# Final rows of a graph network made by GpSimd during the second node pass and scattered as groups are stored

**Trace summary.** One profiled execution on the slowest core, in us unless ns is written; L12 is line 12 of the kernel. 1 busy time (PEld: TensorE's weight loads), 2 busy tenths in 40 slices (PEclk: granted clock), 3 DMA queues, 4 the chain that ended last, 5 costly groups with the idle time before them and its releaser, 6 DMA issues.

```text
span 2152.7 us, 53890 instructions
## 1 busy us (share of the span) xinstructions
PE 1692.0 (79%) x14246; PEld 1444.6 (67%) x14344; DVE 1780.1 (83%) x7827; ACT 1529.4 (71%) x3485; POOL 1095.4 (51%) x1065
## 2 busy tenths in 40 slices
PE   5979999999999798888578777679997777787100
PEld 3657888888888677777466666568885777777100
DVE  5778999999999688888488888779987999999664
ACT  3757788878788577877566666579996999999100
POOL 3105654455545577787567777744430222122576
PEclk9989999999999899999798999989998999999655
DMA  4689666666666577777456666567785888888784
GB/s 143 239 202 217 239 235 232 230 241 244 232 234 210 148 157 160 164 158 156 78 106 120 122 119 118 102 205 248 246 218 189 290 287 291 287 288 288 261 279 148
DMA packets 206640, 437.75 MB, mean 203 GB/s; under 512 B 49624, under 2 KB 87900, under 8 KB 206570
## 3 DMA queue, kind: packets, MB, share of 16 engines
q1 hardware_dynamic: 137018, 361.19, 49.2%
q0 software_dynamic: 56448, 74.95, 19.1%
q10 hardware_dynamic: 13104, 0.81, 1.5%
HBM read 220.18 MB, written 219.18 MB: 204 GB/s over the span
## 4 chain that ended last, share of the span: by engine, by line
PE 37%; issue 15%; ACT 13%; DMA 12%; POOL 10%; DVE 9%; SPq 1%; DVEq 1%; ACTq 0%; POOLq 0%
PE bank L817 15%; ACT hb L1087 7%; PE bank L797 6%; POOL big L503 4%; DMA big<-x_tab,idx 3%; DVE st L1349 2%; POOL msg_tab L514 2%; PE bank L776 2%; POOL x_tab L514 2%; DMA big<-in_x_dram,idx 2%; DMA out_dram<-osb,idx 2%; ACT ht L1236 2%; PE bank L813 2%; PE bank L938 2%; PE bank L948 2%
## 5 line engine op out<-in xcount | busy, mean ns | idle before, releaser
L1349 DVE BATCH_NORM_STATS2 st<-big 128x6 f32<-128x256 f32 x882 | 314.9, 413 | 87.8 <-DMA big<-x_tab,idx 65.4
L817 PE MATMUL bank<-w_sb,ht 128*128 128x256 f32 x1568 | 371.6, 380 | 9.8 <-issue 7.7
L817 PEld LDWEIGHTS bank<-w_sb,ht 128*128 128x128 f32 x1568 | 299.9, 191 | 47.5
L797 PE MATMUL bank<-ident,hb 128*128 128x128 f32 x1568 | 211.1, 278 | 89.6 <-ACT hb L1087 75.7
L503 POOL DMA_INDIRECT big<-x_tab,idx x196 | 193.1, 985 | 144.4 <-issue 51.9
L469 POOL DMA_INDIRECT node_edge<-node_tab,idx x196 | 188.3, 961 | 138.9 <-issue 50.6
L797 PEld LDWEIGHTS bank<-ident,hb 128*128 128x128 f32 x1568 | 178.3, 142 | 119.2 <-issue 83.6
L563 POOL TENSOR_TENSOR big<-big,bias 128x256 f32<-128x256 f32 x98 | 72.0, 734 | 324.1 <-ACT hb L1087 285.4
L1048 ACT ACTIVATE hb<-big,rs 128x256 f32<-128x256 f32 x392 | 207.5, 590 | 21.1 <-DVE rs L1372 21.1
L1087 ACT ACTIVATE hb<-big,rs 128x256 f32<-128x256 f32 x392 | 213.5, 591 | 4.0 <-DVE rs L1372 3.9
L1031 ACT ACTIVATE sd<-mv,eps_col 128x4 f32<-128x4 f32 (+1 forms) x343 | 103.2, 301 | 154.1 <-DVE mv L1358 153.8
(11 more groups left out here) (248 smaller groups left out, 4360.2 us busy)
## 6 DMA issues: line engine op xcount, KB each, us to landing
big<-in_x_dram SPq DMA_DIRECT2D x97, 512.0 KB, 4.2
x_tab<-x1b SPq DMA_DIRECT2D x97, 512.0 KB, 2.9
big<-x_tab SPq DMA_DIRECT2D x97, 512.0 KB, 4.2
out_dram<-x1b SPq DMA_DIRECT2D x97, 512.0 KB, 2.9
x_odd<-x1b SPq DMA_DIRECT2D x48, 512.0 KB
big<-x_odd SPq DMA_DIRECT2D x48, 512.0 KB
msg_tab<-zeros SPq DMA_DIRECT2D x50, 256.0 KB, 2.2
tpw_tab<-tpb SPq DMA_DIRECT2D x49, 256.0 KB, 2.0
```

What stands on the lines that cost most here:

```text
L797: last = nc.tensor.transpose(bank[q][:, (2 * j + k) * P:(2 * j + k + 1) * P], hb[:, s.slot(2, 2), 2 * q + j, k * P:(k + 1) * P], ident[:])
L817: last = mm(y, ht[:, q, (2 * j + k) * P:(2 * j + k + 1) * P], w_sb[:, k, :], start=False, stop=(j == 1 and k == 1))
L1349: last = v.bn_stats(st[:, k, j, :], row)
```

**Old kernel.**

- median of three runs: 2157.86 us
- the profiled execution, time / span: 2154.57 / 2152.7 us
- busy in the span: PE, VectorE, ScalarE, GpSimd: 1692.0, 1780.1, 1529.4, 1095.4 us
- HBM read, written: 220.18, 219.18 MB
- mean granted clock of PE: 0.931

**Task.**

```python
h = relu(layernorm(x));  x = x + gcn(src, dst, h, W, b)
h = relu(layernorm(x))                     # h0 = h[:, :64], h1 = h[:, 64:] as (64, 3)
up0, up1 = h0 @ W_up0, einsum(h1, W_up1)
tpw = mlp(edge_attr_16)                    # four weights of 64 per edge
m0, m1 = tensor_product(tpw, up0[src], up1[src], edge_attr_4)
A0, A1 = segment_sum(m0, dst) @ W_lin0, einsum(segment_sum(m1, dst), W_lin1)
sc0, sc1 = h0 @ Wsc0, einsum(h1, Wsc1)
vv = sum(A1 * A1, -1)
B0, B1 = polynomials of A0 and vv, with A1
o0, o1 = B0 @ WB0 + sc0, einsum(B1, WB1) + sc1
n0 = (o0 - mean(o0)) * rsqrt(var(o0) + eps) * gamma0 + beta0
n1 = o1 * rsqrt(mean(sum(o1 * o1, -1) / 3) + eps) * gamma1
out = x + concat(n0, n1)
```

**Modification.**

`o` stays on chip in `o_rows`, 100,352 bytes in each of 128 partitions, laid over buffers that are not used any more from the third edge pass on (`under` places them). `edge_o` is gone, with its stores and reloads; ScalarE writes squares and `o` to separate tiles. From the second node pass's ninth group on, SyncE reloads one step of `edge_x` for each group, and GpSimd makes the final rows in place. `bias` is split in three bf16 parts and added by PE, one matmul for each half group, and GpSimd's add on `x1` is gone. A short chain finds for each step the last group that one of its nodes lies in; GpSimd scatters a step once so many groups have landed.

```diff
-        edge_o = dram("edge_o", [S, P, 2 * D])
+        o_rows = sb("o_rows", [P, S, 2, D])
 ...
+            def rows_step(s):
+                one = Chain(pool, f["scaled"], 1, s.at())
+                landed(pool, f_in, s)
+                x1, o, scaled = f_x[:, s.slot(0, 4)], o_rows[:, s.k], squares[:, s.slot(0, 2)]
+                g.tensor_tensor(x1[:, :, 0:C], x1[:, :, 0:C], bias[:].unsqueeze(1).to_broadcast([P, 2, C]), ALU.add)
+                one(g.tensor_tensor(scaled, o, scale[:].rearrange("p k c -> p (k c)").unsqueeze(1).to_broadcast([P, 2, D]),
+                                    ALU.mult))
+                g.tensor_tensor(o[:, :, 0:C], scaled[:, :, 0:C], x1[:, :, 0:C], ALU.add)
+                by_channel = [rows[:, :, C:D].rearrange("p i (x c) -> p i c x", x=3) for rows in (scaled, x1)]
+                g.tensor_tensor(o[:, :, C:D].rearrange("p i (c x) -> p i c x", x=3), by_channel[0], by_channel[1],
+                                ALU.add).then_inc(f["rows"].sem, 1)
+
+            run_written_out(S, 0, rows_step)
+            pool.wait_ge(f["rows"].sem, S)
+            pool.wait_ge(thr["first"].sem, 1)
 
             def f_step(s):
-                done(pool, f["rows"], s, 0)
-                if s.k == 0:
-                    all_landed(pool, y_out, G)
+                n = pool.value_load(stores_first[0:1, s.k:s.k + 1], min_val=1, max_val=G)
+                pool.wait_ge(f["stored"].sem, n)
+                settle(pool)
                 for i in range(2):
                     t = 2 * s.k + i
-                    pool.indirect_dma_start(out, rows_of(idx3[:, 0, t:t + 1]), f_rows[s.slot(0, 4)][:, i, :],
+                    pool.indirect_dma_start(out, rows_of(idx3[:, 0, t:t + 1]), o_rows[:, s.k, i, :],
                                             None, bounds_check=N - 1, oob_is_err=False
 ...
@@ SyncE, p2_step
-                if s.k == G:
-                    all_landed(sp, eo_out, S)
-                    for k in range(4):
-                        f_load(Step(0, k, k, S, 4))
+                if XS <= s.k < XS + S:
+                    f_load(Step((s.k - XS) // 4, (s.k - XS) % 4, s.k - XS, S, 4))
 ...
+                if s.live(8):
+                    landed(sp, y_out, s, 8)
+                    sp.sem_inc(f["stored"].sem, 1)
 
             def f_load(s):
                 a = s.slot(0, 4)
+                if s.k == 0:
+                    sp.wait_ge(e3["summed"].sem, S)
                 done(sp, f["rows"], s, 4)
-                for to, table in ((f_o, edge_o), (f_x, edge_x)):
-                    sp.dma_start(to[:, a].rearrange("p a d -> p (a d)"), table[s.at()]).then_inc(f_in[a].sem, 16)
+                sp.dma_start(f_x[:, a].rearrange("p a d -> p (a d)"), edge_x[s.at()]).then_inc(f_in[a].sem, 16)
@@ PE, ahead of e3_step; and p2_step
+            pe.wait_ge(thr["chain"].sem, 5)
+            mm(bank[5][0:S, 0:P], last_group[:], ident[:], start=True, stop=True).then_inc(thr["spread"].sem, 1)
+            pe.wait_ge(thr["of_step"].sem, 2)
+            mm(bank[5][0:1, 0:S], last_of_step[:, 1:2], ident[0:S, 0:S], start=True, stop=True
+               ).then_inc(thr["row"].sem, 1)
 ...
+                        mm(bank[2 + q][:].rearrange("p (j d) -> p j d", j=2)[:, :, 0:P], ones_bf[:],
+                           bias3[:].rearrange("p j d -> p (j d)"), start=True, stop=False)
 ...
@@ ScalarE, e3_step
-                    landed(act, eo_out, s, 7)
 ...
-                    s_act(osb[:, a, :, 0:D].rearrange("p i (k c) -> p i k c", k=4), o, ACT.Square)
-                    nc.scalar.copy(osb[:, a, :, D:2 * D].rearrange("p i (k c) -> p i k c", k=4), o
+                    s_act(squares[:, a].rearrange("p i (k c) -> p i k c", k=4), o, ACT.Square)
+                    nc.scalar.copy(o_flat[:, bass.ds(s.at(5) * (2 * D), 2 * D)].rearrange("p (i k c) -> p i k c", i=2,
+                                                                                          k=4), o
@@ VectorE: p2_step, and f_step, which is gone
-                    done(dve, p2["biased"], s, 3)
-            def f_step(s):
-                if s.live():
 ...
```

More of the change, by code:

```diff
@@ L1 @@
+import math
 from contextlib import ExitStack
@@ L36 @@
 assert TAIL == TAILP * J and 0 < LASTP < T
+assert NG == 1 << 9 and (N + 2 * P) // NG >= G
 class Step:
@@ L176, in build, with under @@
         tpw_tab = dram("tpw_tab", [S, P, 2 * D])
-        edge_o = dram("edge_o", [S, P, 2 * D])
         edge_x = dram("edge_x", [S, P, 2 * D])
         x1_odd = dram("x1_odd", [S, P, J * D])
+        o_rows = sb("o_rows", [P, S, 2, D])
+        o_flat = o_rows[:].rearrange("p s a d -> p (s a d)")
+        cut = [0]
+        def under(shape):
+            n = math.prod(shape[1:])
+            part = o_flat[0:shape[0], cut[0]:cut[0] + n]
+            cut[0] += n
+            assert cut[0] <= S * 2 * D
+            names = "abcd"[:len(shape) - 1]
+            return part.rearrange(f"p ({' '.join(names)}) -> p {' '.join(names)}", **dict(zip(names, shape[1:])))
         ident = sb("ident", [P, P])
-        later = sb("later", [P, 2, 2 * P])
+        later = under([P, 2, 2 * P])
         ones = sb("ones", [P, P])
@@ L191, in build @@
         rank_i = sb("rank_i", [P, T], I32)
-        rank = sb("rank", [P, T])
+        rank = under([P, T])
         rank_hi = sb("rank_hi", [P, G * J], I32)
-        has_dst = sb("has_dst", [P, G * J])
-        columns_later = sb("columns_later", [G, J, G * J])
+        has_dst = under([P, G * J])
+        columns_later = under([G, J, G * J])
         in_column = sb("in_column", [G, J])
-        valid = sb("valid", [P, T])
-        vm1 = sb("vm1", [P, T])
-        node_ok = sb("node_ok", [P, G * J])
+        valid = under([P, T])
+        vm1 = under([P, T])
+        node_ok = under([P, G * J])
         zeros = sb("zeros", [P, 2 * D])
-        w_sb = sb("w_sb", [P, 2, D])
-        b_f = sb("b_f", [3, 3, D])
+        w_sb = under([P, 2, D])
+        b_f = under([3, 3, D])
         b_bf = sb("b_bf", [3, 3, D], BF16)
         b3 = sb("b3", [P, 2 * D], BF16)
-        up_w = sb("up_w", [P, 2, P])
+        up_w = under([P, 2, P])
         lin_w = sb("lin_w", [P, 2, P])
@@ L209, in build @@
         fin_w = sb("fin_w", [P, 2, P])
-        m_sb = sb("m_sb", [P, 3, P])
-        m4_sb = sb("m4_sb", [P, 4 * C])
+        m_sb = under([P, 3, P])
+        m4_sb = under([P, 4 * C])
         sc_twice = sb("sc_twice", [P, 2, C])
@@ L217, in build @@
         idx3 = sb("idx3", [P, 3, T], I32)
[L218 to L223, removed]
+        src_c = under([P, T])
+        dst_c = under([P, T])
+        src_f = under([P, T])
+        dst_f = under([P, T])
+        src_delta = under([P, T])
+        rank_delta = under([P, T])
         int_a = sb("int_a", [P, T], I32)
         int_b = sb("int_b", [P, T], I32)
[L226 to L235, removed]
+        lo_d, hi_d, lo_s, hi_s = (under([P, T]) for _ in range(4))
+        last_in_pair = under([P, T])
+        node_edge = under([P, T, 2, 3])
+        ea16_sb = under([P, T * R])
+        ea4_sb = under([P, T, 4])
+        deg = under([P, G * J])
+        of_node = under([P, G * J, 3])
+        dinv2 = under([P, G * J])
+        alone = under([P, G * J])
+        no_dst = under([P, G * J])
         onehot = sb("onehot", [P, 2, 2, 2, P + G * J], BF16)
-        rbf = sb("rbf", [P, 2, 2, C])
-        mlp_t = sb("mlp_t", [P, 4, P])
-        tpb = sb("tpb", [P, 2, 2, 4, C])
+        rbf = under([P, 2, 2, C])
+        mlp_t = under([P, 4, P])
+        tpb = under([P, 2, 2, 4, C])
         big = sb("big", [P, XS, J * D])
@@ L245, in build @@
         x1b = sb("x1b", [P, 2, J * D])
-        h2b = sb("h2b", [P, 2, J, ROW])
+        h2b = under([P, 2, J, ROW])
         st = sb("st", [P, 2, J, 6])
@@ L251, in build @@
         xg, msg_in = (big[:, i:i + 2, :].rearrange("p b (h a d) -> p (b h) a d", h=2, a=2) for i in (4, 6))
-        hg = sb("hg", [P, 2, 2, D])
+        hg = under([P, 2, 2, D])
         h2 = sb("h2", [P, 2, 2, ROW])
-        hw = sb("hw", [P, 2, 2, D])
-        vb = sb("vb", [P, 2, 2, D])
+        hw = under([P, 2, 2, D])
+        vb = under([P, 2, 2, D])
         own = sb("own", [P, 2, 4])
@@ L258, in build @@
         sidx = sb("sidx", [P, 4, 2], I32)
-        eq = sb("eq", [P, 4, 2, 2 * P])
+        eq = under([P, 4, 2, 2 * P])
         difference = x1b[:, 0, 0:4 * P].rearrange("p (a e) -> p a e", a=2)
-        eq_junk = sb("eq_junk", [P, 2, 2 * P])
+        eq_junk = under([P, 2, 2 * P])
         n_later = sb("n_later", [P, 2])
         coef = sb("coef", [P, 4, 2])
[L264 to L269, removed]
+        addb = under([P, 4, 2, D])
+        dot = under([P, 2, C])
+        products = under([P, 2, 3, C])
+        outer = under([P, 2, 3, C])
+        tmp_a = under([P, 2, C])
+        tmp_b = under([P, 2, C])
         mt = hb[:, 0, 0:2, :].rearrange("p j d -> p (j d)")
         asq = x1b[:, :, 2 * D:4 * D].rearrange("p s (k e) -> p s k e", k=4)
[L272 to L276, removed]
+        f_x = sb("f_x", [P, 4, 2, D])
```

(92 more changed lines are left out.)

**After the run.** Run time went down by 4.0%.

The kernel after the change takes 2069.81 us, the median of four runs (2055.77 to 2074.28), against 2156.76 us; the ratio is 0.9599, with a 95% interval from 0.9566 to 0.9632. The forecast was 2082 us.

The account below looks back on a forecast made before the run. The prediction took VectorE to bound the node pass, 98 groups at 3.64 us, with ScalarE close. Its terms, 2157.9 - 138 + 24 + 12 + 25 + 3, gave 2084 us; it forecast 2082 us, range 2045 to 2118.

Parts of the forecast that it names:

- The stretch behind the last group: After the second node pass: the 138 us on final rows goes, leaving about 24 us of scatters and 12 us of end and landing.
- The pass lengthened by transfers, 25 us: Second node pass: edge_x reloads (43 us of queue time) and scatters (27 us) exceed 60 us of room, stretching it about 25 us.
- The later groups, slowed by the scatters: Later groups of the second node pass: scatters put 27 us of queue time there, part of the 25 us stretch.
- The sum: Whole kernel: 2157.9 - 138 + 24 + 12 + 25 + 3 = 2084 us.
- GpSimd's row step just under a group's time: Second node pass: a GpSimd row step of 1152 elements takes about 3.4 us, against a group's 3.64 us.
- the way that was feared: Second node pass: GpSimd row steps over 5.5 us make SyncE hold back loads for 49 steps; about 2170 us, slower at 0.02.
- PE's bias matmuls fit: Second node pass: PE gets two small bias matmuls a group, which fit beside its other work.
- Threshold chain and bias parts, 3 us: The added threshold chain and the bias parts together cost about 3 us.
- The third edge pass unchanged: Edge pass: bound by ScalarE, it gains nothing from the store it loses.

**Why the prediction was right, and which term had the wrong cause.**

**The main cause of the gain is that 76 of GpSimd's 98 indirect stores, 1.285 us apart, were brought under the second node pass.** With all else of the change in place and only these stores held until the last group was stored, the kernel took 2161.45 us in one run, beside 2151.19 us of the kernel before; with the stores released as groups are stored it took 2069.81 us. Behind the last group's last add lay 148.6 us before, 140.1 us in that experiment and 39.5 us after. Keeping `o` on chip and making the rows on GpSimd is what makes the early stores possible, and by itself brings nothing to speak of.

**The stretch behind the last group: right.** The prediction said that the last 138 us would go, and nine steps of two stores (about 24 us) and 12 us of landing and end would be left, that is 102 us less. Measured are 11 steps, 22 stores in 28.3 us, with 11.2 us around them, and 109.1 us less: before, the stretch began at 2004 us, where VectorE made its last add, not at 2015 us.

**The pass lengthened by transfers, 25 us: the failed step is the cause; the size was 18.2 us.** The prediction had the reloads of `edge_x` fill queues that were already 0.83 busy. But with those reloads all but gone the groups still took 3.79 us, against 3.84 us with them and 3.64 us before the change; and with the reloads whole and GpSimd's two large operations left out they took 3.67 us, at 354 GB/s. What the 49 groups waited for was a lock between two engines: VectorE's `rs<-mv,rs`, 128 x 4, which reads two operands from SBUF (the on-chip memory of the tiles), ended 0.02 to 0.03 us after GpSimd's running operation in 45 of 49 cases, and took up to 1.18 us for 0.155 us of work. With one of its two operands in PSUM (the on-chip memory that PE writes) it took 0.154 us at the median and the groups 3.61 us, with all of GpSimd's work and 358 GB/s. (0.03 us of that came with PSUM alone, as the groups without any GpSimd arithmetic beside them went from 3.64 to 3.61 us too.) The two move together over the profiles: the instruction took 0.20 us more than 0.155 on average where a group took 0.20 us more than 3.64 (the change), 0.16 where it was 0.15 (hardly any reload), 0.03 where it was 0.03 (GpSimd's two large operations left out), and 0.28 where it was 0.31 (PE's bias matmuls left out). The Trainium skill, "SBUF — State Buffer", section "SBUF: two separate sides", says that VectorE and GpSimd share a pair of ports that is locked for a whole instruction by whichever of the two starts first, and that a VectorE instruction with two inputs from SBUF takes part in this against an operation of GpSimd that reads SBUF too. These traces agree, at 0.353 us on average instead of 0.155. VectorE's other instructions of a group read one operand from SBUF, the adds a second one from PSUM, and their durations did not change (0.572 us for the 384-element add, 0.571 before).

**The later groups, slowed by the scatters: foreseen, but not shown to be a matter of full queues.** While scatters ran, 24 groups took 3.94 us each at a DMA share near 0.98, and VectorE waited 8.0 us for the stores of its buffers; with the scatters held back they took 3.64 us. So the scatters are the cause, and they act by making the groups' stores land later. That the queues were full does not explain it by itself. With the mean and variance in PSUM, a stretch with reloads ran at a share of 0.99 and 358 GB/s, the groups' stores landed after 4.5 us at the median, and VectorE waited for them for 0.2 us in all; the stretch with scatters ran at 0.99 and 354 GB/s, the stores landed after 6.0 us, and VectorE waited 10.0 us.

So the lengthening is made up of about 48 x 0.20 = 9.4 us of the lock, 24 x 0.30 = 7.2 us of late landings, and 2.3 us of small VectorE instructions for the bias's parts at the start of the pass, 18.9 us against 18.2 us measured. That the forecast of 25 us came near is luck: half of the lengthening had a cause that the prediction did not have, and the reloads, to which it gave most of the queue time, cost the groups nothing that was measured.

**The sum.** The terms add up to 2084 us, the forecast was 2082 us, and 2069.81 us were measured. In the profiles the stretch at the end lost 7 us more than the sum has, the pass was lengthened by 7 us less, and the stages ahead of the pass, for which the sum has nothing but the threshold chain, were 10.5 us longer. So part of the closeness comes from misses that offset each other.

**GpSimd's row step just under a group's time: wrong by 10%, and without harm in the way that was feared.** The prediction had 3.4 us from an add of 256 elements in 0.73 us (which by elements gives 3.3 us); measured are 3.74 us, above a group's 3.64 us. The miss lies in the sum over vector columns, which gathers with a stride: it takes 1.54 us for 384 elements, where the share by elements is 1.10 us, and more than the 1.28 us of the 512-element multiplication. SyncE was not held: where VectorE was freed of the lock the groups ran at 3.61 us beside steps of 3.70 us.

**PE's bias matmuls fit: right while rows were made.** Without them these groups took 3.95 us instead of 3.84 us, and the kernel 2070.16 us. The 24 groups with scatters took 3.74 us instead of 3.94 us in that one run, and whether the matmuls have a part in this stays open.

**Threshold chain and bias parts, 3 us: right in size.** The bias parts took 2.3 us. The threshold chain cannot be told from the spread, as it ran mostly in a gap in which VectorE had waited for a gather: from the last VectorE instruction of the second edge pass to the first load of the third there were 19.7 us before, and 19.3 to 20.1 us over the seven profiles of the change and its variants, whose code is the same up to the second node pass.

**The third edge pass unchanged: missed by a few us.** The prediction put the effect on it at nothing. From its first load to the statistics' reciprocal there were 233.7 us in the one profile before and 236.4 to 238.0 us in all seven after, so the change most likely costs 2.8 to 4.4 us there. Squares and `o` lie in separate tiles now, and PE sums their columns with six instructions a step in place of four (588 records for 392); it was busy for 226.8 us in this stretch of the profile after, 218.9 us before. That this is the reason was not tried. The rest of the 10.5 us by which the scale weights came later in the profile after lies ahead of this pass, whose first load was issued anywhere from 1403.6 to 1413.8 us over the seven profiles and at 1405.4 us before, so none of it is given to the change.

**What to carry to other kernels.**

A row of queued indirect stores behind a long pass is worth its issue time on GpSimd, and comes off only when each store is tied to the data it has to follow, not to the end of the pass. Before work is given to GpSimd beside a full VectorE, list VectorE's instructions with two operands in SBUF: even one of 128 x 4 waited here until GpSimd's running operation had ended, and one operand in PSUM freed it. A DMA share of 0.83 does not say that only a fifth more can be moved for free: look for a wait on a landing before a pass is called bound by transfers.

**What was unexpected in the hardware.**

- A VectorE instruction of 0.155 us took up to 1.18 us beside a GpSimd operation that reads SBUF too, and ended with it; nothing in the list of waits shows it, only the duration does.
- The queues took 256 KB more for each group at no cost in the pace: 288 GB/s at a share of 0.84 before, 358 GB/s at 0.99 with the groups at 3.61 us. The share of queue time did not tell how much more could be moved.
- Indirect stores of rows did cost: 72 of them, 128 KB each, between 1860 and 2000 us, went with 0.30 us more for each of 24 groups, at 349 GB/s and a share of 0.98. Beside them the store of a group landed after 6.0 us at the median where it took 4.5 us beside plain reloads, at nearly the same GB/s and share (the kernel with the mean and variance in PSUM).
- GpSimd's strided sum took 4.0 ns an element (1543 ns for 384), its contiguous multiplication 2.5 ns (1280 ns for 512).
